# Own rows for z2, wider V transposes ahead of the output projection, and sums stored in runs of eight, in a one-core transformer block

### What does this kernel compute?

```python
def attn_layer(x):                       # called with layernorm(x); its result is added to x
    xn = layer_norm(x, ln1_w, ln1_b)
    q, k = elu(xn @ q_w.T + q_b) + 1, elu(xn @ k_w.T + k_b) + 1
    v = xn @ v_w.T + v_b                 # each as [token, head 16, dim 16]
    kv  = einsum('bhnd,bhne->bnde', k, v)
    qkv = einsum('bhnd,bnde->bhne', q, kv)
    attn = qkv / einsum('bhnd,bnd->bhn', q, k.sum(axis=1))[..., None]
    x = x + attn @ o_w.T + o_b
    h = gelu(layer_norm(x, ln2_w, ln2_b) @ fc_w.T + fc_b)
    return x + h @ proj_w.T + proj_b

x = x + attn_layer(layernorm(x))
x = x + relu(layernorm(x) @ W1 + b1) @ W2 + b2
```

### Which lines change?

Z2 gets rows of its own: the normalisation reads X2 and writes Z2. It no longer waits for RES, and stands at the end of the iteration, after the statistics of X3 and ahead of the normalisation of X, instead of at the head of the next iteration. V is spread over four groups of 16 partitions rather than two: ScalarE writes VN in that order, four DMAs of 64 KB replace two of 128 KB, and eight transposes from 64 rows replace sixteen from 32 rows; they run ahead of the output projection instead of after the last W1 block. ND is laid out as (head, i, s) instead of (head, s, i), so that the store writes runs of eight elements where its elements were eight apart; the token order of the XC load and of the output store follows. VD shares a staging buffer with the first weight.

```diff
+VG = 2 * TA
+VCH = NCH // 2
...
+        Z2 = sb("Z2", [P, TA, C])
...
-        VN = sb("VN", [P, TA, KC * P])
+        VN = sb("VN", [P, VG, KC * P // 2])
...
-        VD = sb("VD", [P, H * P])
-        VC = sb("VC", [P, TA * NCH, 2 * D])
+        STAGE = sb("stage", [P, KC * 3 * C])
+        VD = STAGE[:, 0:H * P // 2]
+        VC = sb("VC", [P, VCH * VG, 2 * D])
...
-        x_rows_c = x.rearrange("(n s jj i a) c -> n jj s i (a c)", s=8, jj=2, i=8, a=TA)
-        out_rows_c = out.rearrange("(n s jj i a) c -> n jj s i (a c)", s=8, jj=2, i=8, a=TA)
+        x_rows_c = x.rearrange("(n s jj i a) c -> n jj i s (a c)", s=8, jj=2, i=8, a=TA)
+        out_rows_c = out.rearrange("(n s jj i a) c -> n jj i s (a c)", s=8, jj=2, i=8, a=TA)
...
                     after(sp, (v_act, q, 1, 1), (v_turned, q - 1, 1, 1), own=True)
-                    for g in range(TA):
+                    for g in range(VG):
                         sp.dma_start(VD[D * g:D * g + D, :], VN[:, g, :]).then_inc(v_moved, 16)
...
-                        mm = pe.matmul(summed[p // 2][32 * j:32 * j + 32, P * place:P * place + P], VC[:, NCH * g + ch, :],
+                        mm = pe.matmul(summed[p // 2][32 * j:32 * j + 32, P * place:P * place + P], VC[:, VG * (ch // 2) + 2 * g + ch % 2, :],
...
-                    turn_rows(X2).then_inc(z2_turned, 1)
+                    turn_rows(Z2).then_inc(z2_turned, 1)
...
+                def turn_v():
+
+                    if not live(q):
+                        return
+                    extra = [(zl, q, 1, 1)] if peeled else []
+                    after(pe, (v_moved, q, 64, 64), (z3l, f, 1, 1), *extra, own=True)
+                    for ch in range(VCH):
+                        mm = pe.transpose(turn[:, VG * D * ch:VG * D * ch + VG * D], VD[0:VG * D, ch:H * P // 2:VCH],
+                                          ident[0:VG * D, 0:VG * D])
+                    mm.then_inc(v_turned, 1)
                 if live(f):
                     for n in range(4):
                         if n == 3:
+                            turn_v()
                             output_projection()
...
                 if not live(f):
+                    turn_v()
                     output_projection()
 
-                if live(q):
-                    extra = [(zl, q, 1, 1)] if peeled else []
-                    after(pe, (v_moved, q, 32, 32), (z3l, f, 1, 1), *extra, own=True)
-                    for ch in range(NCH):
-                        mm = pe.transpose(turn[:, TA * D * ch:TA * D * ch + TA * D], VD[0:TA * D, ch:H * P:NCH],
-                                          ident[0:TA * D, 0:TA * D])
-                    mm.then_inc(v_turned, 1)
...
-                    act.activation(ND[:, :, :, 4 * u:4 * u + 4].rearrange("p h s i -> p i h s"),
+                    act.activation(ND[:, :, 4 * u:4 * u + 4, :].rearrange("p h i s -> p i h s"),
                                    summed[u][:, :].rearrange("p (i h s) -> p i h s", i=4, h=H), ACT.Copy).then_inc(nd_ready, 1)
...
-                        ins = act.activation(VN[:, :, :].rearrange("p g (m t) -> p g m t", m=KC)[:, :, k, :],
-                                             wide[0][:, TT * k:TT * k + TT].rearrange("p (g t) -> p g t", g=TA), ACT.Identity,
+                        ins = act.activation(VN[:, :, :].rearrange("p (g r) (m t) -> p g r m t", g=TA, m=KC)[:, :, :, k, :],
+                                             wide[0][:, TT * k:TT * k + TT].rearrange("p (g t r) -> p g r t", g=TA, r=2),
+                                             ACT.Identity,
...
-                    act.activation(VC[:, :, 0:D].rearrange("p (g c) e -> p c g e", g=TA),
-                                   turn[:, :].rearrange("p (c g e) -> p c g e", g=TA, e=D), ACT.Copy).then_inc(vc_ready, 1)
+                    act.activation(VC[:, :, 0:D], turn[:, :].rearrange("p (c e) -> p c e", e=D), ACT.Copy).then_inc(vc_ready, 1)
...
-                if live(m):
-                    after(dve, (scale["x2"], m, 2, 2), (res_ready, m, 1, 1))
-                    normalise(X2, X2, "x2", rs["x2"], z2_ready)
...
-                    after(dve, (o_ready, b, 1, 1), (yb_ready, b, 1, 1), (z2_turned, b - 1, 1, 1))
+                    after(dve, (o_ready, b, 1, 1), (yb_ready, b, 1, 1), (res_ready, b - 1, 1, 1))
...
                 if live(m):
                     statistics("x3", X3, m, x3_ready, 1)
+                if live(b):
+                    after(dve, (scale["x2"], b, 2, 2), (z2_turned, b - 1, 1, 1))
+                    normalise(Z2, X2, "x2", rs["x2"], z2_ready)
                 if live(a):
                     after(dve, (scale["x"], a, 7, 7))
                     normalise(X, X, "x", rz, z_ready)
```

More of the change, by code:

```diff
@@ L221, in build @@
         WEIGHTS = [
-            (rows_of(wqkv, 0, KC), [w[:] for w in WQKV], VD[:, :], FOLD_1),
+            (rows_of(wqkv, 0, KC), [w[:] for w in WQKV], STAGE[:, :], FOLD_1),
             (rows_of(wproj, 0, FB), [w[:] for w in WPROJ], flat(late), None),
@@ L291, in body @@
                             sp.dma_start(dst[:, j, :, :].rearrange("p m t -> p (m t)"),
-                                         ND[32 * j + part:32 * j + part + D, :, :, :].rearrange("p h s i -> p (h s i)"))\
+                                         ND[32 * j + part:32 * j + part + D, :, :, :].rearrange("p h i s -> p (h i s)"))\
                               .then_inc(moved, 16)
@@ L592, in body @@
                 if live(q):
-                    after(act, (vqk_ready, q, 1, 3), (v_moved, q - 1, 32, 32))
+                    after(act, (vqk_ready, q, 1, 3), (v_moved, q - 1, 64, 64))
                     for k in range(KC):
-                        ins = act.activation(VN[:, :, :].rearrange("p g (m t) -> p g m t", m=KC)[:, :, k, :],
-                                             wide[0][:, TT * k:TT * k + TT].rearrange("p (g t) -> p g t", g=TA), ACT.Identity,
+                        ins = act.activation(VN[:, :, :].rearrange("p (g r) (m t) -> p g r m t", g=TA, m=KC)[:, :, :, k, :],
+                                             wide[0][:, TT * k:TT * k + TT].rearrange("p (g t r) -> p g r t", g=TA, r=2),
+                                             ACT.Identity,
                                              bias=qkv_bias[:, 4 + k:5 + k])
```

### What does the profiler show before the change?

The page is one execution under the profiler, slowest core; times in us unless marked ns, Lnnn a source line. Parts: engine busy times, 40 slices in busy tenths (PEclk is TensorE's granted clock), DMA queues, the critical chain, the costliest instruction groups (busy, mean ns, idle before and its releaser), DMA issues. The chain is left out here.

```text
span 1398.8 us, 33691 instructions
## 1 busy us (share of the span) xinstructions
PE 1312.1 (94%) x11704; PEld 1229.9 (88%) x11704; DVE 926.3 (66%) x1773; ACT 776.6 (56%) x1445; POOL 419.9 (30%) x646
## 2 busy tenths in 40 slices
PE   6487999999999999999999999999999999999987
PEld 6376999999999999999999999999999999999887
DVE  5445767666776766677776677776667777666652
ACT  4242556655555655555665655566565556656543
POOL 1022333232333323233322323332233333222230
PEclk8576999999999999999999999999999999999999
DMA  8445655445665544566544456654445665444510
GB/s 214 67 60 75 92 76 78 70 69 70 89 90 75 73 69 67 75 90 90 75 69 70 68 78 90 88 73 70 70 68 81 90 84 74 70 71 60 80 24 16
DMA packets 120146, 106.95 MB, mean 76 GB/s; under 512 B 14000, under 2 KB 107056, under 8 KB 120112
## 3 DMA queue, kind: packets, MB, share of 16 engines
q1 hardware_dynamic: 120112, 106.50, 52.2%
HBM read 22.56 MB, written 8.39 MB: 22 GB/s over the span
## 5 line engine op out<-in xcount | busy, mean ns | idle before, releaser
L734 DVE TENSOR_TENSOR A<-score,mask 128x512 f32<-128x512 f32 x256 | 165.0, 687 | 148.2 <-PE score L384 148.2
L744 DVE TENSOR_TENSOR hidden_l<-hidden_f,hidden_h 128x512 fp32r<-128x512 f32 x256 | 181.8, 719 | 59.8 <-ACT hidden_h L563 59.8
L563 ACT ACTIVATE hidden_h<-hidden_f 128x512 fp32r<-128x512 f32 x256 | 161.3, 630 | 7.1
L384 PEld LDWEIGHTS score<-QD,KD 48*128 48x128 f32 x1024 | 122.0, 305 | 33.1 <-issue 33.0
L362 PE MATMUL rows<-w_h,hidden_h 128*128 128x256 f32 x512 | 150.7, 294 | 0.3 <-DVE hidden_l L744 0.3
L384 PE MATMUL score<-QD,KD 48*128 48x128 f32 x1024 | 143.9, 410 | 7.3 <-DMA KD<-k_lo 7.3
L656 POOL TENSOR_SCALAR ve_xc<-mv_xc 128x2 f32<-128x2 f32 x32 | 7.0, 219 | 474.4 <-DVE mv_xc L756 474.4
L678 POOL TENSOR_TENSOR early_rows<-early_rows,bo_rows 128x256 f32<-128x256 f32 x64 | 88.2, 1397 | 200.8 <-DVE early_rows L761 200.8
L362 PE MATMUL rows<-wproj_h,hidden_h 128*128 128x256 f32 x512 | 145.1, 283 | 0.0
L362 PE MATMUL rows<-wproj_l,hidden_h 128*128 128x256 f32 x512 | 144.9, 283 | 0.0
L362 PE MATMUL rows<-wproj_h,hidden_l 128*128 128x256 f32 x512 | 144.9, 283 | 0.0
(11 more groups left out here) (128 smaller groups left out, 3973.3 us busy)
## 6 DMA issues: line engine op xcount, KB each, us to landing
QD<-q_hi SPq DMA_DIRECT2D x128, 128.0 KB, 4.9
KD<-k_hi SPq DMA_DIRECT2D x128, 128.0 KB, 6.7
X<-in_x SPq DMA_DIRECT2D x32, 256.0 KB, 2.6
VD<-VN SPq DMA_DIRECT2D x64, 128.0 KB, 3.7
QD<-q_lo SPq DMA_DIRECT2D x64, 128.0 KB, 7.9
KD<-k_lo SPq DMA_DIRECT2D x64, 128.0 KB, 8.5
XC<-in_x SPq DMA_DIRECT2D x64, 128.0 KB
DD<-ND SPq DMA_DIRECT2D x128, 64.0 KB, 2.4
```

The source lines that it names most:

```text
L384: mm = pe.matmul(score[g][:, P * c:P * c + P], KD[64 * g:64 * g + 3 * D, ch:H * P:NCH], QD[64 * g:64 * g + 3 * D, ch:H * P:NCH], start=Tru ...
L563: act.activation(HB[0][:, 2 * n:2 * n + 2, :].rearrange("p k t -> p (k t)"), HF[:, n % 2, :], ACT.Copy).then_inc(signal, 1)
L734: dve.tensor_tensor(A[:, n % 4, :].rearrange("p (c r) -> p c r", c=4), score[n % 2][:, :].rearrange("p (c r) -> p c r", c=4), mask4, ALU.m ...
L744: dve.tensor_tensor(HB[1][:, 2 * n:2 * n + 2, :].rearrange("p k t -> p (k t)"), HF[:, n % 2, :], HB[0][:, 2 * n:2 * n + 2, :].rearrange("p ...
```

### How fast was the old version?

| what | value |
|---|---|
| median of 3 runs | 1398.54 us (1397.34 to 1401.44) |
| the profiled execution: its time, its span | 1400.54 us, 1398.8 us |
| mean granted TensorE clock | 0.97 of full speed |
| TensorE busy | 1312.1 us, 94% of the span |
| VectorE, ScalarE, GpSimd busy | 926.3, 776.6, 419.9 us (66%, 56%, 30%) |
| DMA engines, share of the span of the hardware queue | 52.2% |
| store of the sums to ND (line 553), 64 of them | 1149 ns each |
| k_lo to KD, issue to landing, median | 8.5 us |
| first scores matmul (line 384) of the tile shown below | 741.61 us |

### Did it help?

The edit saved 1.8% of the run time.

The changed kernel takes 1374.26 us (median of 4, 1373.82 to 1374.65) against 1399.05 us; the ratio is 0.9822, 95% interval 0.9805 to 0.9839. That is 24.8 us or 0.775 us for each of the 32 tiles. The granted clock is the same (0.971 against 0.970).

What follows compares the result with a forecast made beforehand. The prediction took TensorE (94% busy) as the bound, with a VectorE chain deciding when it goes on at each tile's end. Its one gain, 32 x 0.9 = 29 us from earlier z2, gave 1370 us, range 1347 to 1392.

Steps and rivals of the forecast that it cites:

- its mechanism: At each tile's end, z2 normalised straight after the x3 statistics lets the z2 transposes start 0.56 to 1.21 us earlier.
- the two prices: z2's normalisation at the end of each tile takes 0.72 us, or 1.37 us when GpSimd's residual sum runs beside it.
- The step that failed: Ahead of the output projection, the remaining half of the V transposes fits into its 0.95 us a tile wait.
- TensorE's halved transposes: Eight V transposes take about half of sixteen's 1.95 us a tile; TensorE reaches the z2 transposes almost 2 us earlier.
- The term left at zero: A faster store of the sums brings the denominators a little earlier, counted as cover for late k_lo, not as gain.
- The forecast of 29: Gain from z2's earlier normalisation over all tiles: 32 x 0.9 = 29 us.
- The way to the other side: V's smaller packets land k_lo 2.5 us later, scores wait 0.6 us a tile: 19 us, 1418 us; slower 0.07.

### Why the prediction came out right, and where its steps failed

**The main cause: z2 no longer stands behind the normalisation of x.** With z2's own rows alone the kernel went from 1400.22 to 1382.44 us; with the whole change but without them it took 1394.42 instead of 1374.26 us. So they are worth 18 to 20 us, 0.56 to 0.63 us a tile. In the trace of the whole change z2 is ready 0.63 us after the x3 statistics instead of 1.93, and the transposes of z2, at which TensorE had been waiting, follow at once. It is the place that pays here: in the iteration shown of the kernel before, z2's pair of instructions followed x's pair without waiting for GpSimd's residual sum (RES), and the 3.9 us that VectorE waited for it in all lie in the first and last tiles. The prediction took 0.56 to 1.21 us a tile from this, said 0.9, and forecast 1370 us against 1374.26 measured, in its range and in its direction. For z2 its mechanism holds.

**Which of the two prices z2's pair has.** The prediction left open whether z2's two instructions take 0.72 us or, beside GpSimd's residual sum, 1.37. Both occur. In the whole change they start 0.21 us before that sum ends (723.07 and 723.28) and take 0.71 us; with the V transposes put back behind the last W1 block they run beside it (from 718.13, the sum from 717.74 to 719.02) and take 1.37, the longest single instruction 1047 ns and the shortest 400. The Trainium skill, "SBUF — State Buffer", section "Who interferes with whom", says that VectorE in a two-port mode contends with GpSimd, and that the one that issues first has the shared ports for its whole instruction while the other is blocked. The traces agree with this only in part: with V put back the pair outlasts the sum (to 719.50), but in the whole change its first instruction overlaps the sum's last 0.21 us in the record and is not longer for it (no instruction of the pair takes over 432 ns between 300 and 1300 us). What mode this instruction ran in, no run shows, and the cause of the longer pair stays open.

**The step that failed: that the V transposes would fit into the wait for the attention rows.** The prediction put them there for free and held the end of the x3 statistics fixed. It took the room from the total, 30.5 us or 0.95 us a tile. In the steady part of the loop the wait was half of that: 11.0 us over 24 tiles between 300 and 1300 us, 0.46 us a tile; the rest lies outside, nearly all of it where the pipeline fills and drains. And the shorter store of the sums (in runs of eight) takes that half away by itself: with z2's rows and the new store and V as before, 0.4 us is left in that stretch (16.5 us in all). So eight transposes, which take 1.03 us, had no room there, and the output projection begins at +14.57 us from the z3 transposes instead of +14.06. Behind it stand the last W1 block, its ReLU and its hidden parts, after which VectorE takes the x3 statistics and z2. Before, VectorE came to these from the X2 addition without waiting for the last hidden part; now it waits 0.50 us for it, and the statistics end 0.48 us a tile later, although the X2 addition starts no later. With the transposes behind the last W1 block the statistics end 0.95 us sooner than in the whole change and the kernel took 1367.62 us: the move costs 6.6 us.

**That TensorE's halved transposes would be a gain.** The prediction counted them as the reason why TensorE reaches the z2 transposes almost 2 us earlier, and said rightly that it can't use that. With V wholly as before, but z2 and the new store changed, TensorE arrives at z2 0.16 us after it is ready and idles 6.8 us there in all; with eight transposes behind the last W1 block, where the sixteen had been, it idles 26.4 us. Work taken from TensorE (62.3 to 35.1 us) has become waiting, 19.6 us of it at this one place, and the time did not fall (1364.76 against 1367.62 us).

**The term left at zero: the shorter store of the sums.** The prediction called it cover against late DMAs. It went from 1149 to 590 ns and was worth 17.6 us on top of z2's own rows (1382.44 to 1364.76 us), as much as these themselves. In the trace it takes TensorE's wait for the attention rows from 31.2 to 16.5 us. In the whole change undoing it cost only 4.2 us (1378.43 against 1374.26 us, with overlapping intervals), since the moved V transposes had taken the room that it makes.

**The sum.** Two parts win 35.3 us (1400.02 to 1364.76 us), the V change takes 9.5 of them back (1364.76 to 1374.26 us), and 25.8 remain; against the runs of the kernel before beside it the whole change measured 24.8. The forecast of 29 came near as one term with the right cause and two errors of opposite sign: the store left at zero, and V's move put at no cost. That its 0.9 us a tile lies so close is luck: it is the middle of two prices, and what the iteration shows is neither, but z2 ready 1.30 us sooner after the statistics, less the 0.48 us by which these came later, 0.82 us.

**The way to the other side did not come.** The prediction's path to a slower kernel was that k_lo lands too late because V takes four DMAs. They cost 2.52 instead of 1.25 us of the queue, but each lands in 2.5 us, k_lo is issued 0.70 us later (+16.12 against +15.42 us from the z3 transposes) and lands 8.0 us after issue instead of 8.5. All scores together wait 8.9 us for it, against 7.3 before, and between 300 and 1300 us they wait 0.3 us.

### What carries over to other kernels?

Where one engine is 94% busy and yet waits once per iteration for another, work taken from it in front of that wait can only lengthen the wait, as here; what pays is the order on the engine that ends the wait. The size of a gap is read from one steady iteration, not from a total that holds the fill and the drain of the pipeline. A gap may be filled only if what stands behind it is not itself the start of the chain that ends the next wait, and after checking that another part of the same change does not close the gap. Parts of one change that meet at the same wait do not add up: undoing the store cost 4 us, adding it to z2's rows alone won 18.

### What did the runs show of the hardware that I had not expected?

ScalarE's copy of 128x512 float32 from PSUM to SBUF took 1149 ns when consecutive elements went to addresses 32 bytes apart, and 590 ns when they went out in runs of eight; only the order of the destination changed. The Trainium skill, "SBUF — State Buffer", section "Door 1: The DMA port swizzle (why `[64,N]` ≈ `[32,N]`)", says that SBUF has lines of 16 bytes and that each access that moves to a new line pays. The runs agree in direction; what part of the 559 ns comes from that, none of them shows.
